# Second attention: another tile for each stage of a step, and a signal of its own for the query copy

## What was changed

Each engine's list of stages gets another order and other leads, and the waits are counted to match. On PE, `scores` of the next tile comes first in a step, `add_state` and `mix` of the step's own tile follow, `project` of the same tile comes near the end, and `gates` stays at lead -4 but ahead of `flip_x2`. On ACT, `squares` moves behind three other stages, `copy_z` directly behind it, and `copy_logits` ahead of `copy_q`. In `copy_q` the square of the queries moves up and raises a new signal `a1_q1`, on which `shifts` waits in place of `a1_qT`. On DVE, SP and POOL the leads grow by one and the order stays. The loop over sequences begins one earlier on SP.

```diff
 SP
-                    stage(8, load_got)
-                    stage(-3, store)
+                    stage(9, load_got)
+                    stage(-2, store)
-            each_body(body)
+            each_body(body, -2)
 POOL
-                    stage(0, causal)
+                    stage(1, causal)
 ACT
-                            need(a, s("a1_mv"), i, r + 8)
-                            need(a, s("a1_var2"), i, r - 1)
+                            need(a, s("a1_mv"), i, r + 9)
+                            need(a, s("a1_var2"), i, r)
...
                         copy(qT1[:, t % 2, :], banks[3][:, 0:P])
+                        a.activation(feats[t % 4][:, 0, :], banks[3][:, 0:P], ACT.Square).then_inc(s("a1_q1"), 1)
                         for hh in range(4):
 
                             a.activation(queriesT[:, hh, :], banks[3][:, 0:P], ACT.Copy,
                                          scale=K[:, C_OWN + hh:C_OWN + hh + 1])
-                        copy(keysT[:, :], banks[3][:, P:2 * P])
-                        a.activation(feats[t % 4][:, 0, :], banks[3][:, 0:P], ACT.Square).then_inc(s("a1_qT"), 1)
-
-                    stage(0, squares)
+                        copy(keysT[:, :], banks[3][:, P:2 * P]).then_inc(s("a1_qT"), 1)
+
+                    stage(1, features)
                     stage(4, root_heads)
-                    stage(1, copy_q)
-                    stage(5, copy_x1)
-                    stage(-4, copy_x2)
-                    stage(-1, copy_z)
                     stage(2, high)
+                    stage(1, squares)
+                    stage(0, copy_z)
+                    stage(-4, copy_logits)
+                    stage(2, copy_q)
+                    stage(-3, copy_x2)
+                    stage(6, copy_x1)
                     stage(5, copy_qkv)
                     stage(-8, copy_sums)
-                    stage(1, features)
-                    stage(-4, copy_logits)
                     roots()
 DVE
-                    stage(-2, add_attention)
-                    stage(7, add_expert(0))
+                    stage(-1, add_attention)
+                    stage(8, add_expert(0))
...
-                    stage(-1, new_state)
-                    stage(6, normalise1)
-                    stage(-3, normalise2)
+                    stage(0, new_state)
+                    stage(7, normalise1)
+                    stage(-2, normalise2)
 PE
                     def shifts(i, t):
-                        need(pe, s("a1_qT"), i, t + 1)
+                        need(pe, s("a1_q1"), i, t + 1)
...
                     def project(i, t):
                         need(pe, s("a1_zT"), i, t + 1)
-                        need(pe, s("a1_gcopy"), i, t - 2)
+                        need(pe, s("a1_gcopy"), i, t - 3)
...
-                    stage(-2, project)
-                    stage(5, flip_x1)
-                    stage(1, flip_q)
-                    stage(-4, flip_x2)
-                    stage(-1, add_state)
-                    stage(-1, mix)
+                    stage(1, scores)
+                    stage(0, add_state)
+                    stage(0, mix)
+                    stage(2, flip_q)
+                    stage(6, flip_x1)
+                    stage(-4, gates)
+                    stage(-3, flip_x2)
                     stage(-8, sums)
                     stage(5, qkv)
-                    stage(-4, gates)
-                    stage(1, shifts)
-                    stage(1, scores)
+                    stage(0, project)
+                    stage(2, shifts)
...
                 def gates(i, t):
                     need(pe, s("a1_x2T"), i, t + 1)
-                    need(pe, s("a1_zT"), i, t + 4)
-                    need(pe, s("a1_x1"), i, t + 3)
+                    need(pe, s("a1_zT"), i, t + 5)
+                    need(pe, s("a1_x1"), i, t + 4)
```

More of the change, by code:

```diff
@@ L257, in stream, with each_body @@
                 run(r, stage)
-        def each_body(body):
-            for i in range(-1, SEQS + 2):
+        def each_body(body, first=-1):
+            for i in range(first, SEQS + 2):
                 body(i)
@@ L734, in roots @@
                     def roots():
-                        if not isinstance(i, int) or 0 <= T * i + r + 7 < TOKENS // P + 9:
-                            need(a, s("a1_mv"), i, r + 8)
-                            need(a, s("a1_var2"), i, r - 1)
-                            a.activation(stds[:, (r + 1) % 2, :], moments[:, (r + 1) % 2, :, 1], ACT.Sqrt,
+                        if not isinstance(i, int) or 0 <= T * i + r + 8 < TOKENS // P + 9:
+                            need(a, s("a1_mv"), i, r + 9)
+                            need(a, s("a1_var2"), i, r)
+                            a.activation(stds[:, r % 2, :], moments[:, r % 2, :, 1], ACT.Sqrt,
                                          bias=eps1[:, :]).then_inc(s("a1_std"), 1)
@@ L1130, in step @@
                 def step(r, stage):
-                    layernorms = not isinstance(i, int) or 0 <= T * i + r + 6 < TOKENS // P + 9
+                    layernorms = not isinstance(i, int) or 0 <= T * i + r + 7 < TOKENS // P + 9
                     def row(i, t):
@@ L1155, in inverse @@
                         if layernorms:
-                            wait_earlier(v, s("a1_std"), T * i + r + 7)
-                            v.reciprocal(recs[:, 0, :], stds[:, r % 2, :])
+                            wait_earlier(v, s("a1_std"), T * i + r + 8)
+                            v.reciprocal(recs[:, 0, :], stds[:, (r + 1) % 2, :])
                     def newton_both(k):
                         if layernorms:
-                            newton(recs, moments[:, r % 2, :, 1], EPS, 1, k)
+                            newton(recs, moments[:, (r + 1) % 2, :, 1], EPS, 1, k)
                     def normalise1(i, t):
@@ L1247, in step @@
                     routes(stage, 0)
-                    stage(-2, add_attention)
-                    stage(7, add_expert(0))
+                    stage(-1, add_attention)
+                    stage(8, add_expert(0))
                     v.drain()
-                    stage(7, add_expert(1))
+                    stage(8, add_expert(1))
                     newton_both(0)
                     routes(stage, 1)
-                    stage(-2, stats2)
+                    stage(-1, stats2)
                     stage(2, product0a)
@@ L1257, in step @@
                     v.drain()
-                    stage(7, stats1)
+                    stage(8, stats1)
                     newton_both(1)
                     routes(stage, 2)
-                    stage(-2, moments2)
+                    stage(-1, moments2)
                     stage(2, product0b)
@@ L1265, in step @@
                     v.drain()
-                    stage(7, moments1)
+                    stage(8, moments1)
                     routes(stage, 3)
@@ L1624, in flip_x1 @@
                         need(pe, s("a1_ln1"), i, t + 1)
+                        need(pe, s("a1_xT"), i, t)
                         need(pe, s("a1_sqr"), i, t - 4)
@@ L1629, in flip_q @@
                         need(pe, s("a1_rope"), i, t + 1)
+                        need(pe, s("a1_qT"), i, t)
                         need(pe, s("a1_sqr"), i, t)
@@ L1653, in flip_x2 @@
                     need(pe, s("a1_ln2"), i, t + 1)
+                    need(pe, s("a1_x2T"), i, t)
                     need(pe, s("a1_sqr"), i, t + 5)
```

## The program it belongs to

```python
split = lambda t: t.reshape(B, S, N_HEAD, D_HEAD)        # 16 heads of 8
q = _apply_rope(_rmsnorm(split(x @ Wq.T + bq), norm_w), cos, sin)
k = _apply_rope(_rmsnorm(split(x @ Wk.T + bk), norm_w), cos, sin)
v = split(x @ Wv.T + bv)
scores = jnp.einsum('bqhd,bkhd->bhqk', q, k)
pattern = jnp.square(scores / D_HEAD) * causal
z = jnp.einsum('bhqk,bkhd->bqhd', pattern, v).reshape(B, S, D_MODEL)
return x + z @ Wo.T * SCALE
```

## Baseline

| | us |
|---|---|
| median of three runs | 1654.16 |
| lowest, highest | 1652.07, 1655.83 |
| profiled execution | 1653.13 |
| its span in the trace | 1651.4 |
| PE busy in the span | 1362.9 (83%) |
| DVE busy | 1022.0 (62%) |
| ACT busy | 734.1 (44%) |
| POOL busy | 706.3 (43%) |

### One profiled run, no edit

The page is one execution under the profiler, slowest core; times in us unless marked ns, Lnnn a source line. Parts: engine busy times, 40 slices in busy tenths (PEclk is TensorE's granted clock), DMA queues, the critical chain, the costliest instruction groups (busy, mean ns, idle before and its releaser), DMA issues.

```text
span 1651.4 us, 40870 instructions
## 1 busy us (share of the span) xinstructions
PE 1362.9 (83%) x13792; PEld 1071.4 (65%) x13792; DVE 1022.0 (62%) x3847; ACT 734.1 (44%) x2207; POOL 706.3 (43%) x760
## 2 busy tenths in 40 slices
PE   4887885579999568788888887888767999999998
PEld 1555655468888335555555555555557999999987
DVE  5788786335555477888888878887633222222268
ACT  1322221122222256766677666666633444444443
POOL 1035546646666412224444434444353355555500
PEclk9998995789999768999999999998979999999999
DMA  4001102355555200101111111110036677677766
GB/s 137 1 27 35 39 32 81 86 149 165 159 164 158 80 4 17 26 21 33 36 39 35 39 31 41 35 37 28 23 107 196 200 230 226 208 226 223 218 200 175
DMA packets 151529, 163.63 MB, mean 99 GB/s; under 512 B 20019, under 2 KB 122299, under 8 KB 151378
## 3 DMA queue, kind: packets, MB, share of 16 engines
q1 hardware_dynamic: 133970, 127.79, 28.1%
q0 software_dynamic: 17408, 33.87, 5.9%
HBM read 116.96 MB, written 46.70 MB: 99 GB/s over the span
## 4 chain that ended last, share of the span: by engine, by line
PE 32%; issue 24%; POOL 17%; DVE 10%; ACT 9%; POOLq 4%; DVEq 2%; DMA 1%; SPq 0%
POOL ys L620 11%; ACT score L759 7%; PE bank L1361 5%; PE bank L1580 4%; PE bank L1560 4%; PE bank L1574 4%; PE bank L1610 4%; POOLq L201 3%; POOL xs L643 2%; POOL xs L608 2%; PE bank L1360 2%; PE bank L1355 2%; POOL word L204 1%; PE bank L1592 1%; PE bank L1626 1%
## 5 line engine op out<-in xcount | busy, mean ns | idle before, releaser
L1398 PE MATMUL bank<-XC,WT 128*128 128x256 f32 x1408 | 345.2, 389 | 24.3 <-DVE XC L1050 24.3
L620 POOL DMA_INDIRECT ys<-YT,spot x288 | 285.2, 990 | 93.0 <-issue 93.0
L635 POOL TENSOR_SCALAR_AFFINE_SELECT score<-score 128x2048 f32<-128x2048 f32 x64 | 139.2, 2174 | 382.9 <-ACT score L759 382.9
L1398 PEld LDWEIGHTS bank<-XC,WT 128*128 128x128 f32 x1408 | 258.9, 194 | 61.8 <-DVE XC L1050 32.1
L674 ACT ACTIVATE HT<-bank,WT 128x256 f32<-128x256 f32 x416 | 174.4, 470 | 234.9 <-PE bank L1398 232.3
L1018 DVE TENSOR_TENSOR YT<-bank,BT 128x256 f32<-128x256 f32 x176 | 74.4, 423 | 309.4 <-DMA ys<-YT,spot 202.8
L1409 PEld LDWEIGHTS bank<-WT,HT 128*128 128x128 f32 x1664 | 202.0, 192 | 5.3
L1409 PE MATMUL bank<-WT,HT 128*128 128x128 f32 x1664 | 202.4, 275 | 0.0
L608 POOL DMA_INDIRECT xs<-xn,idx x128 | 123.1, 962 | 184.8 <-DVE idx L364 146.3
L672 ACT ACTIVATE SG<-bank,WT 128x256 f32<-128x256 f32 x144 | 60.4, 471 | 207.4 <-PE bank L1398 207.4
L643 POOL DMA_INDIRECT xs<-xn,idx x128 | 126.2, 986 | 48.7 <-issue 30.9
(11 more groups left out here) (233 smaller groups left out, 2617.6 us busy)
## 6 DMA issues: line engine op xcount, KB each, us to landing
WT<-w_exp SPq DMA_DIRECT2D x88, 514.5 KB, 3.7
XT<-xs SPq DMA_DIRECT2D x144, 130.0 KB, 2.7
WT<-w_exp SPq DMA_DIRECT2D x72, 258.5 KB, 2.8
got<-ys SPq DMA_DIRECT2D x64, 128.0 KB, 2.7
BT<-b_out SPq DMA_DIRECT2D x89, 64.0 KB, 4.1
ys<-YT,spot POOLq DMA_INDIRECT x288
X<-x_in SPq DMA_DIRECT2D x8, 512.0 KB, 4.2
xs<-xn,idx POOLq DMA_INDIRECT x256, 2.3
```

What stands on the lines that cost most here:

```text
L620: g.indirect_dma_start(ys[n], bass.IndirectOffsetOnAxis(spot[m][:, a_:a_ + 1], 0), YT[u][:, a_, :], None, bounds_check=2 * TOKENS - 1, oob ...
L635: g.affine_select(out=all_scores, in_=all_scores, compare_op=ALU.is_ge, fill=0.0, base=0, pattern=[[0, H], [1, P]], channel_multiplier=-1)\
L1398: last = pe.matmul(hp[:, c, :], WT[m][:, P * cc:P * (cc + 1)], XC[u], start=True, stop=True)
```

## Timing with the edit

The edit saved 4.9% of the run time.

The changed kernel takes 1576.33 us (median of four runs, 1571.47 to 1579.18) against 1654.99 us of the kernel before: a ratio of 0.9512, 95% interval 0.9466 to 0.9558. So it is 4.9% faster, and the medians differ by 78.7 us; forecast were 1,600 us, 54 us less than the first median.

The account below looks back on a forecast made before the run. It took TensorE's wait for ScalarE's squares to bound the second attention's 9.76 us step; VectorE's 8.8 us plus 0.1 us for loops gives 8.9 us, so 64 x (9.76 - 8.9) = 55 us saved: 1,600 us, between 1,572 and 1,638 us.

Parts of the forecast that it names:

- the wait binds the kernel before: Second attention a step: TensorE's next transpose waits for ScalarE to square four shared PSUM banks, 1.64 us of 9.76 us.
- the mix covers the squaring: TensorE: state update and mix, over 2 us, directly behind the scores; nearly all of the 1.64 us wait should leave.
- the early query signal helps: Query copies in the second attention: the signal lets the shifts start before the copies end; no size of its own.
- VectorE comes next: Second attention: VectorE limits next; without its 1.0 us of waits on output projection and square root, about 8.8 us per step.
- The charge for new loops: Mix waits for the attention addition, ScalarE for the gates before copying queries: 0.1 us added, giving 8.9 us per step.
- The case against: Mix stalls on VectorE's addition, projection on ScalarE's copy, each over 1 us: step 10.0 us, kernel about 1,670 us; slower 0.12.

## Review

### Why the prediction was right in direction and too small

The cause of the gain is that TensorE no longer waits for ScalarE; its size is set by VectorE, which comes next. Before, the next step's transposes needed the PSUM banks that ScalarE was squaring, and TensorE waited 1.64 us per step; with its 8.0 us of work that is 9.64 of the 9.73 us of a step. After, it runs the mix of the earlier tile in that time; the wait is 0.23 us, the step went from 9.73 to 8.45 us, and 63 such steps make the 80.8 us that the trace shows.

**That the wait binds the kernel before: right.** The forecast took TensorE's wait for the squares as what sets the step. When GpSimd's mask was cut to one head in the kernel before, VectorE lost the 1.3 us per step that it stood still, and no change of the time could be measured (ratio to the kernel before 0.9974, 0.9930 to 1.0017); the wait stayed at 1.64 us. VectorE did not bind.

**That the mix covers the squaring: right, but not sufficient.** The forecast was that the state update and the mix, put behind the scores, take TensorE's time while ScalarE squares. With the transposes put back in front of the mix the changed kernel took 1729.47 us, and TensorE waited 2.5 us per step for the squares. But with the mix alone moved, in the kernel before, it took 1717.08 us, and with the lead of the input transpose alone undone, in the changed kernel, 1696.43 us; all three are slower than the kernel before. In the last two TensorE waited 1.7 and 1.9 us per step for the copy of the transposed input, and its mean clock was 0.86 and 0.85. The forecast spoke only of the mix; the larger lead of the input transpose is necessary too. That the change had it was luck as far as the forecast goes.

**That the early query signal helps: not shown.** I said that it lets the shifts start before the copies end. With the shifts put back on the old signal the time was the same, 1576.49 us.

**That VectorE comes next: right; the size of its step was the term that failed.** I took 1.0 us of VectorE's waits off a step of 9.76 us, called that 8.8 us, and added 0.1 us for new loops of waiting: 8.9 us. Measured are 8.45 us. I had counted two waits of VectorE, for the projection and for the square root, 20.4 and 20.3 us from 760 to 1160 us; two more stood in the same list:

```profile
DVE state L1226 <- PE bank L1580: 5.6, 10, 1.0
...
DVE hsum L1169 <- ACT sq L771: 1.8, 3, 0.6
```

All four are 48.1 us, over 41.1 steps of 9.73 us 1.17 us each. VectorE's busy time also fell from 8.12 to 8.01 us per step. 9.73 - 1.17 - 0.11 = 8.45 us. Of these terms the 0.11 us could not be known ahead; with the four waits alone the forecast would have been 8.56 us. The remaining 0.44 us of a step in which VectorE is not busy are gaps in which it waits for no other engine by the list, and they are as long as before. That the busy time hardly moved is partly chance: 1.3 us of it before and 1.4 us after are an instruction standing still beside GpSimd's mask, but not the same one, and the forecast took all of it for work.

**The charge for new loops: the waits came, and cost nothing.** The case against was that the mix stalls on VectorE's addition and the projection on ScalarE's copy, over 1 us each. The mix now waits 0.95 us per step for the attention addition; for the projection the list has 0.4 us in the whole stretch. ScalarE's wait for the gates, the other loop, is 0.76 us per step. TensorE has the time for its wait, with 7.23 us of work in a step of 8.45 us, and ScalarE for its own, with 6.25 us. I had also used 8.0 us for TensorE's work, which held stretches at the lower clock.

**What binds now.** VectorE is busy 8.01 us of 8.45, and about 1.4 us of that is the rotation standing still while GpSimd masks. With the mask cut to one head the changed kernel takes 1501.52 us and TensorE is busy 98%. With the whole mask, but VectorE's stages reordered and the mask moved to a place where VectorE reduces and reads PSUM, it takes 1526.40 us.

### What to carry to other kernels

In a software pipeline across in-order engines, look for the work that needs only older results and put it behind the instruction that starts a long handover; then check every other handover of that step, because moving the mix alone lengthened the kernel by 4.5% here, and the whole change, with one more tile of lead for the input transpose, shortened it by 4.9%. To size what is left, subtract all the waits of the next engine in the list, not the two largest, and judge the waits of an engine by its own slack: 0.95 us of new waiting in front of the mix cost nothing. Where a tiny instruction has a mean of 1.4 us, and another of its size 0.15 us, it is standing still: look for what runs beside it, and move one of the two.

### What the runs showed of the hardware

TensorE's busy time for the same matmuls changed with the clock that it was granted: 1.00 in the changed kernel (7.23 us per step), 0.94 before (8.0 us) and 0.86 with only the mix moved (8.9 us). It does not follow the mean clock exactly, which is a mean over the whole stretch: 0.92 went with 7.9 us (the transposes back in front of the mix) and 0.85 with 8.5 us (the input transpose at its old lead). The length of the wait doesn't rank the clocks: with the transposes back in front of the mix TensorE waited 2.5 us per step, the longest, and was granted 0.92. Stretches of two steps of the kernel before show the clock inside a step (us, busy times, clock):

```profile
940.50:942.70 2.20, 0.58 (x4) 0.40 (x5) 1.56 (x9) 2.20 (x5) 0.06 (x1) 1.00 0.00 0
942.70:944.90 2.20, 2.19 (x80) 1.79 (x84) 2.13 (x4) 1.68 (x9) 2.20 (x1) 1.00 0.04 7
...
950.80:953.00 2.20, 0.57 (x4) 0.40 (x5) 1.57 (x9) 2.20 (x5) 0.06 (x1) 1.00 0.02 6
953.00:954.80 1.80, 1.79 (x48) 1.32 (x52) 1.73 (x3) 0.92 (x5) 1.80 (x1) 0.60 0.03 9
954.80:956.60 1.80, 1.80 (x39) 1.42 (x38) 1.80 (x9) 1.12 (x6) 1.36 (x2) 0.50 0.00 0
```

After 2.2 us in which TensorE was busy for 0.57 us the clock fell to 0.50, the 1.2 GHz level, while it was fully busy; the step before had the same gap and kept 1.00, the 2.4 GHz level. The first 32 matmuls of the mix took 1.94 us in the one and 1.08 us in the other. So a wait of TensorE can be followed by a loss of its own: with only the mix moved, where the wait was as long as before, the step grew by 0.98 us, and TensorE's busy time at the lower clock by about 0.9 us.

On VectorE, an instruction of 128x2 elements took 1.44 us on average beside GpSimd's mask and 0.146 us away from it. A `tensor_scalar` of 128x128 in float32, with one tile as operand, stood still as well (2.07 us against 0.35 us), which I had not expected of it; two reductions (0.29 and 0.41 us), a reciprocal (0.15 us) and an addition with an operand in PSUM (0.27 us) did not.
